# Adaptive-norm layers: the condition norm placed inside the attention loop, gate rows made by one product, readerless products on TensorE

## What was changed

The condition norm's eight parts leave DVE's list ahead of the attention and go into groups 1 to 8 of the loop; its transposition, product and Gelu go behind the loop. The two gate rows per batch entry are made by one pair of products over 4 rows (`gate_products`), copied by ACT, and spread over the partitions by four products. The row norms wait for each half's squares on its own and go ahead of the second q, k, v product, in bank 7. POOL starts on the second half after the first half's last difference and not after the head factors; ACT makes the second half's high parts ahead of the loop. Products that no one reads are added (`busy`, and four of 512 columns ahead of the q and k transposes). Some semaphores are merged.

```diff
@@ gpsimd
-            pool.wait_ge(sem("factors_ready"), 1)
+            pool.wait_ge(sem("qks_ready"), 2)
             for k in range(2):
                 v, f = head_values(1, k)
                 G.tensor_tensor(v, v, f, ALU.mult).then_inc(sem("second_scaled"), 1)
-            v, f = head_values(1, 2)
-            G.tensor_tensor(v_rows(1), v, f, ALU.mult).then_inc(sem("vs_second"), 1)
             for k in range(2):
                 pool.wait_ge(sem("second_high"), k + 1)
                 v, hi, lo = qk_parts(1, k)
                 G.tensor_tensor(lo.bitcast(F32R), v, hi, ALU.subtract).then_inc(sem("qks_second"), 1)
+            v, f = head_values(1, 2)
+            G.tensor_tensor(v_rows(1), v, f, ALU.mult).then_inc(sem("vs_second"), 1)
@@ tensor
+            def busy(count):
+                for _ in range(count):
+                    T.matmul(PS[:, 0, 0:P], ident[:, :], ones[:, :], start=True, stop=True)
+
+            busy(10)
             pe.wait_ge(sem("ld_x"), 16)
...
+                if i < 3:
+                    busy(2)
             m.then_inc(sem("ada_mm"), 1)
+            busy(2)
...
+            def gate_products():
+                pe.wait_ge(sem("bup_ready"), 2)
+                dst = PS[0:B, 5, 0:2 * D].rearrange("p (i d) -> p i d", d=D)
+                T.matmul(dst, condT[:, :], gate_parts(w_ada[:, :]), start=True, stop=False)
+                T.matmul(dst, ones[0:1, 0:B], gate_parts(b_ada[:, :]), start=False, stop=True)\
+                    .then_inc(sem("grow_mm"), 1)
+
+            def gates_spread():
+                pe.wait_ge(sem("grow_ready"), 1)
+                pe.wait_ge(sem("xT_ready"), 2)
+                pe.wait_ge(sem("nu_read"), 1)
+                for b in range(B):
+                    m = T.matmul(PS[:, 6 + b // 2, (b % 2) * 2 * D:(b % 2 + 1) * 2 * D],
+                                 ident[0:B, b:b + 1].to_broadcast([B, P]), gate_row, start=True, stop=True)
+                    if b % 2 == 1:
+                        m.then_inc(sem("gates_mm"), 1)
+
             def row_norms(k):
-                pe.wait_ge(sem("squ_ready"), 2 * k + 2)
                 for t in range(NT):
-                    m = T.matmul(PS[:, 1, t:t + 1], SQ[:, t * P:(t + 1) * P], ones[:, 0:1], start=True, stop=True)
+                    if t % HT == 0:
+                        pe.wait_ge(sem(("squ_ready", "squ_second")[t // HT]), k + 1)
+                    m = T.matmul(PS[:, NORM_BANKS[k], t:t + 1], SQ[:, t * P:(t + 1) * P], ones[:, 0:1], start=True, stop=True)
                 m.then_inc(sem("nu_mm"), 1)
...
+            busy(4)
             for n in range(2):
                 transposed(u, "u1_ready", n, "u1T_mm", 4)
...
-                if t == 3:
+                if t == 1:
+                    pe.wait_ge(sem("xT_ready"), 2)
                     row_norms(0)
...
+                if t == 3:
+                    gate_products()
+                if t == 5:
+                    gates_spread()
...
-            pe.wait_ge(sem("ccond_ready"), 1)
             pe.wait_ge(sem("nu_read"), 1)
-            T.transpose(PS[:, 1, 0:B], c_cond[:, :], ident[0:B, 0:B]).then_inc(sem("cT_mm"), 1)
-            pe.wait_ge(sem("cT_ready"), 1)
-            pe.wait_ge(sem("ld_w1"), 32)
-            T.matmul(PS[:, 1, 16:16 + B], w1[:, :], cT[:, :], start=True, stop=True).then_inc(sem("hc_mm"), 1)
...
-            for b in range(B):
-                for g, part in enumerate((G1, G2)):
-                    c = slice(part * D, (part + 1) * D)
-                    dst = PS[:, 6 + b // 2, (b % 2) * 2 * D + g * D:(b % 2) * 2 * D + (g + 1) * D]
-                    T.matmul(dst, condT[:, b:b + 1].to_broadcast([P, P]), w_ada[:, c], start=True, stop=False)
-                    m = T.matmul(dst, ones[0:1, :], b_ada[:, c], start=False, stop=True)
-                if b % 2 == 1:
-                    m.then_inc(sem("gates_mm"), 1)
+            pe.wait_ge(sem("factors_ready"), 1)
+            for _ in range(4):
+                T.matmul(PS[:, 1, :], ident[:, :], uT[:, 0:HALF], start=True, stop=True)
...
-                if grp == 0:
-                    pe.wait_ge(sem("hcT_ready"), 1)
                 scores(2 * grp)
...
+            pe.wait_ge(sem("ccond_ready"), 1)
+            pe.wait_ge(sem("exp_done"), 2 * NGRP - 1)
+            T.transpose(PS[:, 1, 0:B], c_cond[:, :], ident[0:B, 0:B]).then_inc(sem("cT_mm"), 1)
             values(NGRP - 1)
+            pe.wait_ge(sem("cT_ready"), 1)
+            pe.wait_ge(sem("ld_o"), 64)
+            T.matmul(PS[:, 1, 16:16 + B], w1[:, :], cT[:, :], start=True, stop=True).then_inc(sem("hc_mm"), 1)
             o_transposes(NGRP - 2)
             o_transposes(NGRP - 1)
...
+            pe.wait_ge(sem("hcT_ready"), 1)
             transposed(u, "oh_ready", 0, "ohT_mm")
@@ scalar
             for t in range(NT):
+                if t == 3:
+                    act.wait_ge(sem("grow_mm"), 1)
+                    A.activation(gate_row, PS[0:B, 5, 0:2 * D], ACT.Copy).then_inc(sem("grow_ready"), 1)
...
-            act.wait_ge(sem("hc_mm"), 1)
-            A.activation(hcT[:, :], PS[:, 1, 16:16 + B], ACT.Gelu, bias=bias1[:, 0:1]).then_inc(sem("hcT_ready"), 1)
...
+            for k in range(2):
+                second_high(k)
             for n in range(B * NH // 2):
...
-                if n in (1, 3):
-                    second_high(n // 2)
...
+            A.activation(table_scratch[:, :], magic_neg[:, :], ACT.Gelu)
+            act.wait_ge(sem("cT_mm"), 1)
+            A.activation(cT[:, :], PS[:, 1, 0:B], ACT.Copy).then_inc(sem("cT_ready"), 1)
+            act.wait_ge(sem("hc_mm"), 1)
+            A.activation(hcT[:, :], PS[:, 1, 16:16 + B], ACT.Gelu, bias=bias1[:, 0:1]).then_inc(sem("hcT_ready"), 1)
@@ vector
-            for part in range(8):
-                cond_norm(part)
             norm_clamp(0)
...
+                if 1 <= grp <= COND_PARTS:
+                    cond_norm(grp - 1)
```

More of the change, by code:

```diff
@@ L218, in program @@
         res = ar
+        gate_row = pexp[0:B, 3, 0:2 * D]
         table_scratch = sb("table_scratch", [P, 1])
@@ L242, in program @@
         QKV_BANKS = (2, 3, 4, 0)
+        NORM_BANKS = (7, 1)
         LAST_PARTS = ((0, 4), (4, 6), (6, 8))
@@ L308, in _ @@
                 load(w_qkv[:, i, :], a[f"L0_cond_w_{k}"], "ld_qkv")
-                load(b_qkv[:, i, :], row(f"L0_cond_b_{k}").to_broadcast([P, D]), "ld_bqkv")
-            load(w1[:, :], a["L1_cond_W1"], "ld_w1")
+                load(b_qkv[:, i, :], row(f"L0_cond_b_{k}").to_broadcast([P, D]), "ld_qkv")
+            load(w1[:, :], a["L1_cond_W1"], "ld_o")
             sp.dma_start(bias1[:, :], a["L1_cond_bias1"].rearrange("(n a) -> n a", a=1),
-                         allow_slow_non_contiguous=True).then_inc(sem("ld_w1"), 16)
+                         allow_slow_non_contiguous=True).then_inc(sem("ld_o"), 16)
             load(bias2[:, :, :], a["L1_cond_bias2"].rearrange("(k d r) -> d k r", k=4, r=R), "ld_bup")
@@ L371, in _ @@
             G.affine_select(out=ident[:, :], in_=ident[:, :], compare_op=ALU.not_equal, fill=1.0, base=0,
-                            pattern=[[-1, P]], channel_multiplier=1).then_inc(sem("ident_ready"), 1)
+                            pattern=[[-1, P]], channel_multiplier=1).then_inc(sem("ones_ready"), 1)
             G.memset(BIG2[:, :], 0.0).then_inc(sem("pool_a"), 1)
@@ L381, in _ @@
             pool.wait_ge(sem("pool_a"), 2)
-            G.memset(vs[:, :, :, HD:HD + 1].rearrange("p t h c -> p (t h) c"), 1.0).then_inc(sem("v_ones"), 1)
-            pool.wait_ge(sem("factors_ready"), 1)
+            G.memset(vs[:, :, :, HD:HD + 1].rearrange("p t h c -> p (t h) c"), 1.0).then_inc(sem("pool_a"), 1)
+            pool.wait_ge(sem("qks_ready"), 2)
             for k in range(2):
@@ L437, in _ @@
             T = nc.tensor
-            pe.wait_ge(sem("ident_ready"), 1)
-            pe.wait_ge(sem("ones_ready"), 5)
+            pe.wait_ge(sem("ones_ready"), 6)
+            def busy(count):
+                for _ in range(count):
+                    T.matmul(PS[:, 0, 0:P], ident[:, :], ones[:, :], start=True, stop=True)
+            busy(10)
             pe.wait_ge(sem("ld_x"), 16)
@@ L468, in transposed, with gate_parts @@
                 m.then_inc(sem(done), 1)
+            def gate_parts(v):
+                return v.rearrange("p (i d) -> p i d", d=D)[:, G1:G2 + 1:G2 - G1, :]
+            def gate_products():
[13 more added lines that the diff above has]
+                        m.then_inc(sem("gates_mm"), 1)
             def row_norms(k):
-                pe.wait_ge(sem("squ_ready"), 2 * k + 2)
                 for t in range(NT):
-                    m = T.matmul(PS[:, 1, t:t + 1], SQ[:, t * P:(t + 1) * P], ones[:, 0:1], start=True, stop=True)
+                    if t % HT == 0:
+                        pe.wait_ge(sem(("squ_ready", "squ_second")[t // HT]), k + 1)
+                    m = T.matmul(PS[:, NORM_BANKS[k], t:t + 1], SQ[:, t * P:(t + 1) * P], ones[:, 0:1], start=True, stop=True)
```

(32 more changed lines are left out.)

## What the kernel has to compute

```python
# layer 0: modulated norm, attention in 16 heads, gated residual
ada = t_emb @ w_ada + b_ada                      # six rows of 128 per batch entry
sh_msa, sc_msa, g_msa, sh_mlp, sc_mlp, g_mlp = jnp.split(ada, 6, axis=-1)
xn = layer_norm(logmap0(x))
xm = expmap0(xn * (1 + sc_msa) + sh_msa)         # needs the norm of each row
q, k, v = (_to_heads(plin(xm, w, b)) for w, b in qkv_weights)
scores = jnp.einsum('bhqd,bhkd->bhqk', qt, kt) / math.sqrt(HD)
attn = jax.nn.softmax(scores, axis=-1)
out_h = expmap0(jnp.einsum('bhqk,bhkd->bhqd', attn, vt))
attn_out = plin(_from_heads(out_h), w_o, b_o)
x = mobius_add(residual, expmap0(g_msa * logmap0(attn_out)))
...
# 64 routed experts, then layer 1, whose condition network begins with
c = layernorm(cond) * ln_gamma + ln_beta         # 4 x 128
h = gelu(c @ W1 + bias1)                         # read after the attention
```

## The kernel as it stood

| what | before |
|---|---|
| profiled execution | 356.38 us, span 354.6 us |
| busy share of the span | PE 87%, DVE 80%, ACT 55%, POOL 18% |
| chain that ended last, by engine | PE 55%, DVE 27%, issue 9%, ACT 6% |
| input x on the chip, first transposes start | 4.83 us |
| transposes of the normalised rows (L467) start | 13.33 us |
| last difference of q and k, first half (L1366) ends | 43.43 us |
| first exponential (L941) starts | 48.27 us |
| last values of the attention (L535) end | 88.74 us |
| granted TensorE clock, 22.8 to 37 / 37 to 54 / 54 to 88 us | 0.65 / 0.50 / 0.99 |

### Its profile

One profiled execution on the slowest core, in us unless ns is written; L12 is line 12 of the kernel. 1 busy time (PEld: TensorE's weight loads), 2 busy tenths in 40 slices (PEclk: granted clock), 3 DMA queues, 4 the chain that ended last, 5 costly groups with the idle time before them and its releaser, 6 DMA issues.

```text
span 354.6 us, 5660 instructions
## 1 busy us (share of the span) xinstructions
PE 307.6 (87%) x1600; PEld 223.3 (63%) x1600; DVE 283.7 (80%) x771; ACT 195.8 (55%) x362; POOL 62.9 (18%) x65
## 2 busy tenths in 40 slices
PE   4877989999799990499999999999999999896286
PEld 3644656654489790345777888888888888632136
DVE  4989944567799759679489999999999998669994
ACT  2322567878354107742556666666666666439742
POOL 6000529400000000201022322222222223000020
PEclk9986559999975566569999999999999999999599
DMA  5700000000810000000299998777776750000002
GB/s 144 185 11 2 0 0 2 3 0 3 289 38 3 0 0 2 0 0 2 80 209 198 200 205 188 189 173 179 174 168 163 167 138 1 0 0 0 1 2 59
DMA packets 34484, 28.17 MB, mean 79 GB/s; under 512 B 20947, under 2 KB 30175, under 8 KB 34336
## 3 DMA queue, kind: packets, MB, share of 16 engines
q1 hardware_dynamic: 34464, 27.93, 34.8%
HBM read 27.13 MB, written 0.79 MB: 79 GB/s over the span
## 4 chain that ended last, share of the span: by engine, by line
PE 55%; DVE 27%; issue 9%; ACT 6%; DMA 1%; POOLq 1%; POOL 1%; DVEq 0%; ACTq 0%
PE PS L698 34%; PE PS L535 4%; DVE pmax L1698 3%; PE PS L507 3%; PE PS L522 3%; PE PS L837 2%; PE PS L820 2%; ACT pexp L941 1%; ACT SQ L906 1%; DVE BIG L1366 1%; DMA xt<-in_x_dram 1%; DVE nh L1336 1%; DVE qkv L1757 1%; PE PS L681 1%; PE PS L688 1%
## 5 line engine op out<-in xcount | busy, mean ns | idle before, releaser
L698 PE MATMUL PS<-hTs,wsplit 128*128 128x512 f32 x384 | 99.3, 394 | 0.6 <-POOL wsplit L414 0.6
L698 PEld LDWEIGHTS PS<-hTs,wsplit 128*128 128x128 f32 x384 | 71.7, 188 | 19.4 <-POOL wsplit L414 2.0
L414 POOL TENSOR_TENSOR wsplit<-BIG,wsplit 128x384 fp32r<-128x384 f32 x32 | 32.5, 1017 | 160.7 <-ACT wsplit L1052 114.6
L1022 ACT ACTIVATE SQ<-PS 128x512 f32<-128x512 f32 (+1 forms) x66 | 39.5, 598 | 35.6 <-PE PS L698 33.0
L698 PE MATMUL PS<-qkT,wsplit 128*128 128x512 f32 x192 | 55.3, 397 | 1.0 <-DVE qkT L1660 1.0
L1584 DVE TENSOR_TENSOR PS<-SQ,PS 128x512 f32<-128x512 f32 x62 | 43.0, 693 | 11.1 <-PE PS L698 5.5
L1029 ACT ACTIVATE qkT<-PS 128x512 fp32r<-128x512 f32 x62 | 37.1, 599 | 15.0 <-DVE PS L1666 14.7
L1660 DVE TENSOR_TENSOR qkT<-PS,qkT 128x512 fp32r<-128x512 f32 x62 | 42.6, 687 | 2.5 <-ACT qkT L1029 0.7
L1666 DVE TENSOR_TENSOR PS<-PS,BIG 128x512 f32<-128x512 f32 x62 | 42.8, 690 | 0.0
L698 PEld LDWEIGHTS PS<-qkT,wsplit 128*128 128x128 f32 x192 | 35.9, 188 | 10.1 <-DVE qkT L1660 1.9
L941 ACT ACTIVATE pexp<-PS 128x1024 f32<-128x1024 f32 x32 | 31.0, 1022 | 8.6 <-PE PS L522 8.5
(11 more groups left out here) (341 smaller groups left out, 478.4 us busy)
## 6 DMA issues: line engine op xcount, KB each, us to landing
BIG<-cw_dram SPq DMA_DIRECT2D x60, 256.0 KB, 4.0
BIG<-in_L_cond_W_dram SPq DMA_DIRECT2D x1, 2048.0 KB, 8.8
BIG<-in_L_ffn_We_gate_dram SPq DMA_DIRECT2D x32, 64.0 KB, 3.5
BIG<-in_L_ffn_We_up_dram SPq DMA_DIRECT2D x32, 64.0 KB, 3.2
BIG<-in_L_ffn_We_down_dram SPq DMA_DIRECT2D x32, 64.0 KB, 3.0
xt<-in_x_dram SPq DMA_DIRECT2D x1, 512.0 KB, 4.0
w_ada<-in_L_cond_w_ada_dram SPq DMA_DIRECT2D x1, 384.0 KB, 3.8
w_f<-in_L_cond_w_f_dram SPq DMA_DIRECT2D x1, 256.0 KB, 3.8
```

The source lines that it names most:

```text
L414: G.tensor_tensor(wsplit[:, j, :, 1, :], ringw[:, j, :, :], wsplit[:, j, :, 0, :].bitcast(F32), ALU.subtract).then_inc(sem("w_split"), 1)
L698: m = T.matmul(dst, w[:, cw_, 0:n], x[:, cx, :], start=(start and i == 0), stop=(stop and i == 2), skip_group_check=skip)
L1022: A.activation(sil[0:m, par, :], PS[0:m, par, :], ACT.Silu).then_inc(sem("silu_done"), 1)
```

## A guess before measuring

Ahead of the attention a chain mostly on DVE binds, in the loop TensorE and ACT's exponentials together. Terms: 3.0 + 0.7 + 1.1 - 0.3 - 0.7 - 0.1 - 0.5 = 3.2 us saved, so 354.0 us, range 351.4 to 356.8.

## Timing with the edit

The edit saved 0.69% of the run time.

The changed kernel took 354.49 us (median of 4 runs, 352.63 to 356.21) against 357.32 us before (four runs, 356.82 to 357.47): a ratio of 0.9931, interval 0.9903 to 0.9958. In a second series the median of ten was 354.99 us (352.86 to 358.2) against 356.68 before (31 runs), ratio 0.9943 (0.9908 to 0.9979). So it is faster by about 0.6%. Its times spread over 3.6 us and 5.3 us, where those before spread over 0.65 us in the four runs and 2.4 us in the 31.

What follows compares the result with a forecast made beforehand.

Steps and rivals of the forecast that it cites:

- Factor sooner by 3.0 us: Ahead of the attention: row norms, cut by halves and moved, end near 18.3 us, so DVE goes on about 3.0 sooner.
- Second scaling of q and k on DVE: Ahead of the loop: with POOL idle it falls from 1.46 to 0.70 us, 0.7 us saved.
- ACT's two high parts of the second half: Leaving the exponentials saves about 1.8 us; making them before the first exponential may give 0.7 back: 1.1 net.
- Gate row: Ahead of the attention: ACT's copy of it among the squares adds 0.3 us to the chain.
- Gelu table behind the loop: Last output transposes wait for a table load of 1.28 us, a copy and a product: 0.7 us added.
- Condition parts in the loop: They fall into DVE's gaps in the loop, adding 0.1 us.
- Products without a reader: Twelve between x and the normalised rows' transposes take 3.5 us, mostly hidden: 0.5 us added.
- The strongest way to the other side: Clock low at the start, readerless products 0.58 us each: 9.6 us lost, 363 us; chance of slower overall 0.10.

## Looking back

### Why the prediction was right in sum and wrong in terms

The forecast was 354.0 us, in 351.4 to 356.8, and 354.49 was measured (354.99 in the second series). The main cause of the 2.8 us (1.7 in the second series) is the one it put first: the condition norm no longer holds DVE ahead of the row norms' factor. In two traces of the changed kernel the factor starts at 18.89 and 18.98 us, against 21.32 before. With the norm put back there alone the kernel took 357.6 us, against 354.99 with it in the loop and 356.68 before the change: the whole gain goes with it.

How far these 2.4 us travel depends on TensorE. They travel to the end of the attention where the gate rows' products stand behind those of q, k and v, and no longer between them. Beside that kernel stands the one with the norm put back; there the gate products cost the rows of q, k and v nothing (8.32 us from the factor to the last row's end, 8.38 with them behind), so the two differ in the norm's place. One trace of each, both from the quick end of its ten executions:

| us | gate products behind, norm in the loop | condition norm put back |
|---|---|---|
| row norms' factor starts | 18.96 | 21.34 |
| last row of q, k, v ends | 27.34 | 29.66 |
| first exponential starts | 44.07 | 46.40 |
| reciprocal behind the attention starts | 86.70 | 88.83 |
| time of the traced execution | 352.89 | 355.11 |

In the two traces of the changed kernel itself, executions of 356.21 and 354.92 us, part of the lead is lost on the way: the last row of q, k and v, for which DVE waits for TensorE's products, ends at 28.60 and 30.29 us (29.48 before), and the reciprocal behind the attention starts at 89.23 and 89.42 us (90.49 before). No quick execution of the changed kernel was traced.

The gain also needs the products without a reader at the front. With these alone taken out the kernel took 358.0 us, 0.7 more than the kernel before in the same series, and in its trace the sixteen records of the norms take 3.41 us, where they took 1.84 before the change.

The terms of the forecast, by the first of these two traces (356.21 us) where no other is named:

- Factor sooner by 3.0 us: 2.4 measured. The norms ended at 18.37 us, as forecast; DVE started 0.5 us after that.
- Second scaling of q and k on DVE, with POOL idle beside it, from 1.46 to 0.70 us: right (1.42 for both). That the two differences behind it (the low parts of q and k) would also fall, from 1.99 to 1.24 us each, was missed: 1.5 us more, of which a wait of 0.47 us for ACT's first high part takes some back. With POOL put back beside them alone, both took the longer times again, and the kernel 356.34 us.
- ACT's two high parts of the second half moved from between the exponentials to ahead of them, 1.1 us net: 0.15 in the first trace and 1.14 in the second. From the last difference to the fifth exponential 11.07 and 10.08 us passed, 11.22 before. The first four exponentials do follow without a break, but the fifth then waits for TensorE, 2.62 us at a granted clock of 0.67 in the first trace and 1.70 us at 0.84 in the second (43.5 to 54 us). The forecast left this wait out.
- Gate row, 0.3 us: 1.55. It was costed as a copy on ACT; the products themselves stand in TensorE's list between those of q, k and v and hold both ACT and DVE. With them moved behind, the eight rows took 6.98 us and not 8.30. In the second trace the rows took 9.90 us at a lower clock.
- Gelu table behind the loop, 0.7 us: 0.75.
- Condition parts in the loop, 0.1 us: no cost is seen. From the fifth exponential to the end of the last 33.81 us passed, 32.97 before. But 32.97 us also passed with the parts in the loop and the gates' products moved behind, and 33.32 both in the second trace and with the norm put back ahead, that is, without any part in the loop. So nothing shows the 0.84 us to be theirs.
- Products without a reader, a cost of 0.5 us: wrong in kind. In the first trace they delay nothing (transposes of the normalised rows at 13.28 us, 13.33 before), and without them at the front the kernel loses its gain. The strongest way to the other side, a low clock that puts them on the chain, does occur, at 3 us and not at 9.6: with the expert weights' load order changed, one execution had a granted clock of 0.50 from 11.2 to 18.0 us, started the transposes at 16.48 us and lost the lead.

The sum came out near in part by luck. Up to the reciprocal behind the attention the two traces save 1.26 and 1.07 us where the forecast had 3.2. In the first, the missed gain on the differences is smaller than the missed costs: against the forecast 1.25 us more for the gates, 0.95 less from the high parts and 0.74 more in the rest of the loop. The median stands close to the forecast because it is the middle of times that spread over 5.3 us, with executions of 352.9 to 358.2 us. In the first trace 1.07 us more went to a wait for the fifth expert pair's weights. Loading these earlier took the wait away and left the median at 355.11 us, so this wait is not what sets the typical time.

What stays open: how the 2.6 us of the condition norm and the 1.35 us of POOL's start, which is not clear of noise, add up within a spread of 5 us; what the gates cost in the median, since the kernel with them behind was 1.8 us under the kernel before of its series and the changed kernel 1.7 under that of its own; and what the 0.84 us in the loop are.

### What to carry to other kernels

When work leaves one engine's list, look at what the next step waits for then. Here 1.2 us of slack on DVE had hidden TensorE: in two traces of the kernel before, one with the expert weights loaded earlier, the first record of the full clock lies 2.7 us apart (16.8 and 19.5 us), and the factor starts only 0.2 us apart (21.32 and 21.54). Without that slack, and without any product that no one reads, one and the same kernel took 353.6 to 359.9 us, and two traces of it, 4.3 us apart, differ by the speed of TensorE in the norms and the q, k, v products. Products that no one reads were worth their place where TensorE otherwise reached the chain at its low level; they belong where nothing waits behind them. Where ten times spread over more than the difference sought, a single trace shows mechanisms but not the sum, and traces are compared best at the same end of their spreads.

### What the runs showed of the hardware

The granted clock of the profile can't be read ahead of the first change that it records. Here are stretches of two executions of the changed kernel without any readerless product (length, busy us of PE, clock, DMA share, GB/s), the one of 354.41 us, then the one of 358.67:

```profile
18.50:22.00 3.50, 3.50 (x14) 1.00 0.03 7
```

```profile
18.50:22.00 3.50, 3.50 (x13) 1.00 0.13 30
```

Both say 1.00, yet six of the second's q, k, v records take 4.19 us where the first's take 2.18. The trace's records of the clock begin at the full level, at 16.8 us in the first and at 25.4 us in the second; the durations say that until then the lower level held. With the front products in, the first such record began at 4.8 to 6.0 us in the five traces that kept the lead at the factor or had the condition norm put back, and at 7.8 us in the one that lost it, where the clock fell again at 11.2 us although TensorE was busy for 3.14 of the 3.4 us between. Before the change it began at 16.8 us, and the eight records of the transposes of x took 1.94 us, against 1.04 in the changed kernel. The Trainium skill, page "TensorE: Matmul & The Clock Gate", section "What's actually happening", states that the throttled level is the default and that activity releases it; the later rise without the products agrees.

When exactly it rises and falls differs between executions of one kernel, and no run here controls it.
